# A decoder layer on one core: selection placed behind its scores, the factor behind its gate, and table products moved one stage earlier

### Which function is being tuned?

```python
# x [4, 512, 1024] -> 2048 tokens = 16 tiles of 128
x = x + attention(layernorm(x))                 # causal, 32 heads of 32
x = x + cross_attention(layernorm(x), ctx)      # 1601 keys, 8 groups of 4 heads, with a mask
x = x + ffn(layernorm(x))

def ffn(h):                                     # HID 1024, BOT 64, RDIM 48, 256 slots, K 8
    query = h @ Wq.T
    router_scores = (query @ Wr.T) @ (aux_keys @ Wr.T).T / sqrt(48) + log_rel
    top_scores, top_idx = top_k(router_scores, 8)
    attn = query . aux_keys[top_idx] / sqrt(64) + log_rel[top_idx]
    aux_out = softmax(attn) @ aux_values[top_idx] @ Wvd.T @ Wvu.T
    log_var = log1p(var(h)); norm_var = log_var / (mean(log_var) + 1e-6)
    learned = gelu(h @ Wu1.T + bu1) @ Wu2.T + bu2
    u = clip(norm_var * 0.5 + sigmoid(learned) * 2.5, 0, 5)
    gate = sigmoid(gate_w1 * clip((u - 0.5) / 1.5, 0, 1) + gate_bias)
    gate = where(gate < 0.05, 0, gate)
    return h + gate * aux_out
```

### Which lines change?

In stage e, the selection of tile t stands on DVE directly behind the scores of tile t, and no longer at the beginning of the next turn with the output halves inside it. On POOL the factor of a tile stands directly behind its own uncertainty and gate, before the uncertainty of the next tile; on ACT the tanh `learned` comes before the copy `lowered`. The tables' loads, the three products and the copies of the score tables move into the last iteration of stage d, in buffers that this iteration has done with, as does the normalisation of tile 0. The PSUM bank O of stage d is kept for the value product and for the turned weights of stage e. The three vectors (log_rel, bu1, wu2) are loaded at the beginning of stage e.

```diff
 # stage d, SyncE, in the last iteration
+                if it == last_it:
+                    sp.wait_ge(k_ready, ITS)
+                    sp.wait_ge(tr_done, filled(("last", QT - 2), last_it))
+                    sp.wait_ge(sum_ready, last_it * QT)
+                    ffn.load_tables(sp)
 # stage d, TensorE
             every(pe, body, last_it)
+            pe.wait_ge(mx_done, ITS * NB * 2)
+            ffn.route_product(pe, SC[:, 0, 0, :])
             for r in range(4):
                 values(last_it, QT - 1, last_it % 2, r)
+            ffn.route_keys(pe, SC[:, 0, 1, :])
             way_out(last_it, QT - 1, FLUSH, ITS)
+            ffn.value_product(pe)
 # stage d, ACT
             every(act, body, last_it)
+            ffn.route_copy(act, SC[:, 0, 0, :])
+            ffn.first_rows(act)
             copy_out(last_it, QT - 1)
+            ffn.key_copy(act, SC[:, 0, 1, :])
 # new in class Ffn
+    def route_product(self, pe, acc):
+        pe.wait_ge(self.tab_in, self.NTAB * 16)
+        self.nc.tensor.matmul(acc[0:RD, 0:NS], self.wrT, self.keysT, start=True, stop=True).then_inc(self.rk_done, 1)
+    def route_keys(self, pe, acc):
+        pe.wait_ge(self.rk_ready, 1)
+        self.nc.tensor.matmul(acc[0:BOT, 0:NS], self.wr, self.rk[:, :], start=True, stop=True).then_inc(self.m_done, 1)
+    def value_product(self, pe):
+        pe.wait_ge(self.av_in, self.NAV * 16)
+        for m in range(2):
+            for c in range(CC):
+                last = self.nc.tensor.matmul(self.O[:, m * BOT:(m + 1) * BOT],
+                                             self.avT[:, c * NS + m * P:c * NS + (m + 1) * P],
+                                             self.wvdT[:, c * BOT:(c + 1) * BOT], start=c == 0, stop=c == CC - 1)
+        last.then_inc(self.av_done, 1)
+    def first_rows(self, act):
+        act.wait_ge(self.early_in, self.NEARLY * 16)
+        act.wait_ge(self.coef_ready, 1)
+        self.nc.scalar.activation(self.hn0[:, :], self.X0[:, 0, :], ACT.Identity, bias=self.less[:, 0:1],
+                                  scale=self.rstd[:, 0:1]).then_inc(self.hn_ready, 1)
 # stage e, POOL
-            for t in range(NT + 1):
-                if inside(t):
-                    uncertain(t)
-                if inside(t - 1):
-                    factor(t - 1)
+            for t in range(NT):
+                uncertain(t)
+                factor(t)
 # stage e, TensorE
             rows_t(0)
-            route_tables()
             for t in range(NT + 2):
                 if inside(t):
                     project(t)
-                if t == 0:
-                    route_keys()
-                    value_tables()
                 if inside(t - 1):
                     weights_t(t - 1)
 # stage e, ACT
-            normal(0)
+            ffn.value_copy(act)
+            copy_t(0)
             normal(1)
-            copy_t(0)
-            route_tables()
+            constants_of()
...
                 if inside(t - 1):
+                    learned(t - 1)
+                if t == 0:
+                    up_weights()
+                if inside(t - 1):
                     lowered(t - 1)
-                if inside(t - 1):
-                    learned(t - 1)
 # stage e, DVE
-            def picked(t, between):
+            def picked(t):
                 dve.wait_ge(rs_ready, t + 1)
-                picks.mark(nc.vector.max(top[:, :], rs[:, 0, :]))
-                between(0)
-                picks.settle()
+                picks(nc.vector.max(top[:, :], rs[:, 0, :]))
...
-                between(1)
...
             for t in range(NT + 3):
-                def between(half):
-                    if inside(t - 3):
-                        out_half(t - 3, half)
-
-                if inside(t - 1):
-                    picked(t - 1, between)
-                else:
-                    between(0)
-                    between(1)
+                if inside(t - 3):
+                    out_half(t - 3, 0)
+                    out_half(t - 3, 1)
                 if inside(t):
                     biased(t)
                 if inside(t - 1):
                     learned(t - 1)
                 if inside(t):
                     cubed(t)
                     biased_scores(t)
+                    picked(t)
...
                 if inside(t - 1):
+                    low(t - 1)
                     weighed(t - 1)
-                    low(t - 1)
```

### What does the profiler show before the change?

How to read it: one execution, slowest core, us unless ns; L and a number is a source line. 1 busy time by engine, 2 the same in 40 slices (tenths; PEclk the granted TensorE clock), 3 DMA queues, 4 the chain that set the end, 5 groups by cost and what they waited for, 6 DMA issues and landing times. The chain is left out here.

```text
span 3143.8 us, 56845 instructions
## 1 busy us (share of the span) xinstructions
PE 2977.1 (95%) x20474; PEld 2222.6 (71%) x20474; DVE 2304.2 (73%) x5316; ACT 2131.3 (68%) x4024; POOL 464.0 (15%) x504
## 2 busy tenths in 40 slices
PE   7999999788998799699999999999999999999987
PEld 6887888656665578577777777777777777777654
DVE  6444443289998534688888988889888898888555
ACT  2111111189999410599999999999999999999754
POOL 1210121000000000112112121212121212121012
PEclk9999999899999899899999999999999999999998
DMA  5434343499899688312122222212121212121411
GB/s 181 138 121 148 101 141 107 101 238 223 215 223 218 200 256 258 97 39 63 46 57 50 52 57 80 60 42 66 36 68 34 68 35 68 35 68 24 111 62 61
DMA packets 333973, 333.99 MB, mean 106 GB/s; under 512 B 17728, under 2 KB 251776, under 8 KB 333312
## 3 DMA queue, kind: packets, MB, share of 16 engines
q1 hardware_dynamic: 333696, 330.35, 39.2%
HBM read 229.62 MB, written 100.66 MB: 105 GB/s over the span
## 5 line engine op out<-in xcount | busy, mean ns | idle before, releaser
L1205 ACT ACTIVATE d_prob<-d_prob,d_nmax 128x1608 f32<-128x1608 f32 x512 | 835.9, 1633 | 18.2 <-DVE d_nmax L1269 18.2
L1122 PE MATMUL d_T<-feed_ident,d_prob 128*128 128x128 f32 x6144 | 837.9, 273 | 1.4 <-ACT d_PT L1216 0.8
L1122 PEld LDWEIGHTS d_T<-feed_ident,d_prob 128*128 128x128 f32 x6144 | 732.9, 141 | 57.5 <-issue 11.9
L1216 ACT ACTIVATE d_PT<-d_T 128x512 f32<-128x512 f32 x1024 | 595.5, 593 | 150.1 <-PE d_T L1122 149.0
L1105 PE MATMUL d_SC<-cross_K,d_Q 128*128 128x402 f32 x2048 | 642.3, 395 | 16.4 <-DMA d_x<-x 15.4
L1269 DVE CUSTOM_DVE_ANT_0 d_prob<-d_SC,cross_mask 128x804 f32<-128x804 f32 x512 | 508.6, 993 | 187.1 <-PE d_SC L1105 187.1
L1269 DVE CUSTOM_DVE_ANT_0 d_prob<-d_SC,cross_mask,d_nmax 128x804 f32<-128x804 f32 x512 | 535.5, 1046 | 0.6 <-PE d_SC L1105 0.4
L1105 PEld LDWEIGHTS d_SC<-cross_K,d_Q 128*128 128x128 f32 x2048 | 309.3, 191 | 255.5 <-issue 129.0
L1144 PE MATMUL d_O<-d_PT,d_V 128*32 128x512 f32 x3072 | 408.7, 604 | 0.3 <-ACT d_PT L1222 0.3
L637 ACT ACTIVATE b_prob<-b_prob,b_nmax 128x128 f32<-128x128 f32 (+3 forms) x512 | 283.9, 556 | 135.6 <-DVE b_nmax L691 134.5
L1280 DVE COPY d_PT<-d_T 128x512 f32<-128x512 f32 x512 | 351.0, 686 | 4.6 <-PE d_T L1122 4.6
(11 more groups left out here) (175 smaller groups left out, 3907.9 us busy)
## 6 DMA issues: line engine op xcount, KB each, us to landing
cross_kraw<-in_ctxT SPq DMA_DIRECT2D x128, 201.0 KB, 3.9
a_wraw<-in_wqkvT SPq DMA_DIRECT2D x48, 512.0 KB, 6.0
qk_hi<-a_st_hi SPq DMA_DIRECT2D x64, 256.0 KB, 2.4
qk_lo<-a_st_lo SPq DMA_DIRECT2D x64, 256.0 KB, 2.3
b_Q<-qk_hi SPq DMA_DIRECT2D x64, 256.0 KB, 5.1
b_Q<-qk_lo SPq DMA_DIRECT2D x64, 256.0 KB, 6.4
b_K<-qk_hi SPq DMA_DIRECT2D x64, 256.0 KB, 8.0
b_K<-qk_lo SPq DMA_DIRECT2D x64, 256.0 KB, 8.5
```

The lines of the kernel that those rows point to most:

```text
L1122: last = nc.tensor.transpose(T[:, b, c * P:(c + 1) * P], prob[:, n % RING, (4 * g + c) * P:(4 * g + c + 1) * P], ident[:, :])
L1205: nc.scalar.activation(prob[:, n % RING, :], prob[:, n % RING, :], ACT.Exp, bias=nmax[:, s, 1, n:n + 1], scale=-1.0, accum_out=rsum[:, s, ...
L1216: nc.scalar.activation(PT[:, qt % 2, 4 * g:4 * g + 4, j * P:(j + 1) * P], T[:, slot_of(use), :].rearrange("p (c t) -> p c t", t=P), ACT.Co ...
```

### How fast was the old version?

| | |
|---|---|
| time, median of 3 runs | 3144.06 us (3138.87 to 3146.89) |
| profiled execution | 3145.6 us, span 3143.8 us |
| share of the span that PE / DVE / ACT / POOL are busy | 95% / 73% / 68% / 15% |
| stage e, from its first transfer to the end of the span | 2955.46 to 3143.8 us |
| mean granted TensorE clock | 0.98 of full speed |

### Faster or slower?

Faster: a run takes 1.2% less time than it did.

| | before | after |
|---|---|---|
| time, median | 3145.47 us (3138.87 to 3150.48, 4 runs) | 3108.05 us (3103.93 to 3111.03, 4 runs) |
| ratio after / before | | 0.9881 (95% interval 0.9857 to 0.9905) |
| span of the profiled execution | 3143.8 us | 3103.3 us |
| busy share PE / DVE / ACT / POOL | 95% / 73% / 68% / 15% | 96% / 74% / 69% / 15% |

By the medians the kernel is 37.4 us faster. 3112 us were predicted, with 3104 to 3123 as the range.

What follows compares the result with a forecast made beforehand. The prediction took a ring through ACT, DVE and POOL to bound the feed-forward, above TensorE's floor. Loop 22, start 6 and end 4 us sum to 32: 3144 - 32 = 3112 us, 8 times in 10 between 3104 and 3123.

Steps and rivals of the forecast that it cites:

- a ring through ACT, DVE and POOL sets the pace, and TensorE is the floor: Cross attention's end and feed-forward, from about 2937 us: a tile takes 10.10 us, TensorE busy 8.54, with gaps of 0.65 and 0.89.
- The floor: Feed-forward loop: with both gaps closed TensorE becomes the limit, at 8.65 us a tile.
- the 22 us for the loop: Feed-forward loop: 15 tiles, each 1.45 us shorter, 22 us less.
- The start: Feed-forward's start: products move to the cross attention's end, delaying it some 2 us, but tile 0 follows directly; net about 6 us less.
- The end: Kernel's end: 3 us off TensorE's 4.97 us wait for the last weights, and one factor fewer waited for; say 4 us less.
- The single us for the factor: Kernel's end: one factor fewer is waited for, the part of the 4 us beyond the 3 for the last weights.
- The three terms: Loop 22 us, feed-forward's start about 6 us and kernel's end 4 us less, 32 us in sum.
- The strongest way to the other side: Loop: packed TensorE's clock falls to 1.2 GHz, 17 us a tile, about 3240 us; held unlikely, any slowdown given 0.02.

### Why was the prediction right?

**The measured outcome.** The kernel went from 3145.47 to 3108.05 us. The main cause is the feed-forward's loop: its orders alone, put into the kernel before, took it to 3114.87 us. A turn, which is one tile, fell from 10.10 to 8.42 us, and that makes 24.9 of the 37.4 us that the profiled execution is shorter from the end of the cross attention on. The rest is 6.3 us at the feed-forward's start and 6.1 us at its end.

**The step "a ring through ACT, DVE and POOL sets the pace, and TensorE is the floor" was right.** A ring is a chain of waits that is back at its start one turn later. Before, one turn went round like this: the tanh `learned` of tile t-1 left ACT behind the copy `lowered`; POOL took it through the uncertainty and then the factor of tile t-2; DVE had waited 2.23 us for that factor with an output half, and the selection of the next tile stood in the middle of the output halves; the selection released the weights on ACT, behind them stood base (the rescaling of the tile in place), behind that the copy of the query, and TensorE waited 0.65 us for the first and 0.89 us for the last. From the query on the next scores, the next tanh and the next factor followed. The change cuts this ring twice. After it ACT waits 1.51 us for TensorE in each turn, where TensorE had waited for ACT. The Trainium skill, in "TensorE: Matmul & The Clock Gate", section "Architectural detail: the array is 16× 32×32, not 1× 128×128", says that ACT and DVE take their queues strictly in order; the trace agrees, since in the kernel before MATCH_REPLACE8 started at 3067.80 us, behind an output half that ran from 3067.07, with its input MAX8 done at 3064.83:

```profile
3064.41 0.42 DVE L1867 MAX8 e_top<-e_rs 128x8 f32<-128x256 f32 x1
...
3067.80 0.41 DVE L1870 MATCH_REPLACE8 e_rep<-e_top,e_rs 128x256 f32<-128x256 f32 x1
```

**What the prediction did not say is that either cut is enough.** With the changed kernel's factor put back to its old place, turns stayed at 8.42 us; with its selection put back, 8.42 us too; with each of the two moves alone, and ACT's old order, 8.42 us again. With all three undone they were 10.11 us and the kernel took 3141.18 us. The two moves are not two gains that add: each takes the wait for the factor out of the path to the next tile's scores. The selection's move lets the selection run before that wait, the factor's removes the wait. ACT's exchange of two steps alone brought 9.15 us, 0.96 us of the 1.69, since it only brings the tanh forward on the closed ring; with either move it brings nothing in a turn. Beyond the loop they do add a little: from the last tile's query to the end it took 20.71 us with all undone, 17.6 with ACT's exchange alone, 17.89 with the selection's move alone, 16.21 with the factor's, 14.65 with everything. Parts of these stretches ran at a low granted clock, so the differences are not the orders' alone.

**The floor was mis-sized, and the 22 us for the loop came out by luck.** The prediction took 8.65 us a turn, from 8.54 us of busy time, over 15 turns. Measured were 8.42 us. The tail of the projection adds to the busy time only where nothing follows at once: its 16 products are busy for 4.47 us in both kernels, but in the changed one the turning of the weights starts 4.30 us after their start. From the first tile's query to the third's nothing was gained (16.59 us before, 16.55 after), so 13 turns count: 13 x (10.10 - 8.42) = 21.8 us. A gain too small per turn and two turns too many cancelled. The other 3.1 us of the 24.9 are two turns of 11.67 us in the profiled execution of the kernel before, during which the granted clock was below full. The trace with all three orders undone has the same ring and no such turn, so the ring does not always bring them. How often they come was not measured; the six traces with turns of 8.42 us have none, and a granted clock of 1.00 from 2992 to 3086 us. A part of the loop's gain can be this.

**The start came out at 6.3 us, predicted 6, but by another sum.** The value product was expected to delay the end of the cross attention by 2 us. It takes 3.68 us there, and the next stage begins 4.43 us behind the last turning in place of 3.14, 1.3 us later; but the normalisation of tile 0 is done by then, and TensorE's first operation of the feed-forward comes 4.48 us behind that turning in place of 4.51. The 6.3 us are 2.0 between that operation and the first projection and 4.5 between the first projection and its query, less 0.2 for the first table products inside the cross attention. Of the 2.0, 1.1 are the table product that stood in front of the projection, and 0.9 are the first turnings of the feed-forward, at a granted clock of 0.50 before (the first line) and 1.00 after (the second):

```profile
2956.83 1.97 PE L1579 MATMUL e_T<-feed_ident,e_hn 128*128 128x128 f32 x8 [3.89 <-ACT e_hn L1693]
...
2953.89 1.06 PE L1640 MATMUL e_T<-feed_ident,feed_hn 128*128 128x128 f32 x8 [0.32 <-PEq L999]
```

Of the 4.5, 3.8 are the products behind the projection, and 0.7 the projection itself, 6.26 us after 6.95. The prediction put this projection at a granted clock of 0.80; that is the mean from 2955 to 2980 us, and over the projection it was 0.65 before and 0.73 after. So about 1.6 of the 6.3 us go with the clock, a term that the prediction did not have. In the kernel before, as in the one with the loop's orders alone, TensorE stood idle for 3.89 us in front of these turnings and the clock was low for some 10 us, from shortly before them on; in the seven traces with the products moved it stood idle for 0.32 us there, and the turnings took 1.06 us. The tables alone took the kernel to 3141.18 us and the loop's orders alone to 3114.87: 4.7 and 31.0 us by the medians, near the 37.4 of both.

**The end was mis-sized.** 4 us were predicted, 6.1 measured. TensorE's wait for the last weights fell by 3.35 us, from 4.97 to 1.62, near the 3 predicted. The single us for the factor stands against the other 2.7, which the runs do not divide. DVE's wait of 2.57 us for the last but one factor is gone, and the four last output products took 2.05 us at a granted clock of 0.50 before, 1.30 at 1.00 after. With the whole change and only the factor put back, the end is 2.05 us longer, in part at a clock of 0.50.

**The three terms all erred low:** 22, 6 and 4 us were predicted, 24.9, 6.3 and 6.1 measured in the two traces. Of the 5.4 us that the sum of 32 lacks to 37.4, 3.1 are the two long turns and 2.1 the end.

**The strongest way to the other side did not happen.** The prediction held it possible that TensorE, packed to 100%, falls to the lower level of its clock. Throughout the loop this would have shown as turns of 17 us. From 2980 to 3088 us the kernel after had a granted clock of 1.00, with TensorE busy 106.86 of 108 us.

### What carries over to other kernels?

When an engine that is the bottleneck by its busy time still shows short gaps in every turn, follow the ring that ends in the gap round all engines, and look for an operation that has its inputs long before it starts and stands behind a wait for something else: moving that one operation, or what it stands behind, opens the ring. Here one cut was enough, so a change with several should be taken apart before each is given a share; once the ring was below the floor, further cuts showed only at the end, where there is nothing to overlap. A product moved to the end of the previous stage is not paid where it fits beside the other engines' last steps, here 3.68 us of product for 1.3 us of a later stage start, and those are hidden by an input prepared ahead. Where TensorE stood idle between two stages, read the clock behind that gap before you put a time to the first operations.

### What did the runs show of the hardware?

The granted clock was low for a spell near the feed-forward's start in eight of the nine traces, but not at the same work and not for the same time. In the two with the products at the beginning of the feed-forward (the kernel before, and it with the loop's new orders) the spell lasted some 10 us, from 2955.6 and 2957.7 us on. In the kernel after, and in it with all three orders undone, it lasted some 3 us and fell on the first projection. With only the factor's or only the selection's place undone, and with each of these two moves alone, the first projection ran at full clock, and a spell of some 7 us came 17 us behind its start. With ACT's order alone there was none. Busy time per stretch, first of the kernel after, then of the one with only the factor's place undone:

```profile
2956.00:2958.00 2.00, 1.94 (x4) 1.35 (x5) 0.47 (x4) 1.14 (x2) 0.66 (x1) 0.57 0.92 240
2958.00:2960.00 2.00, 2.00 (x5) 1.20 (x4) 0.00 (x0) 1.70 (x3) 0.00 (x0) 0.58 1.17 328
2960.00:2962.00 2.00, 2.00 (x9) 1.33 (x7) 0.00 (x0) 1.84 (x5) 0.00 (x0) 1.00 1.15 192
```

```profile
2961.00:2967.00 6.00, 4.57 (x16) 2.96 (x16) 0.47 (x4) 4.72 (x10) 0.70 (x1) 1.00 1.07 257
...
2972.00:2976.00 4.00, 2.47 (x10) 1.34 (x8) 1.70 (x4) 3.97 (x7) 0.00 (x0) 1.00 1.11 277
...
2979.00:2982.00 3.00, 3.00 (x8) 1.68 (x7) 1.66 (x5) 1.06 (x5) 1.31 (x5) 0.50 1.11 302
2982.00:2984.00 2.00, 2.00 (x5) 1.22 (x5) 1.09 (x5) 2.00 (x5) 0.00 (x0) 0.50 1.16 292
```

The spell turned the turn that it fell into from 7.49 us (the kernel after) to 10.76. So two kernels with the same loop can differ by 3 us in one profile by where the spell falls, and what the moved products gained before the first tile's query was in part given back behind it in these four traces. The two levels are 1.2 and 2.4 GHz (0.50 and 1.00 in the rows), and the Trainium skill, in "TensorE: Matmul & The Clock Gate", Part 1, puts the lower one down to how busy TensorE has been recently. Here that agrees for the spell at 2979 us, with TensorE busy 2.47 of the 4 us from 2972. It is less plain for the kernel before, where the clock fell twice in the loop, at 3000 us and here, to 0.55:

```profile
3010.00:3112.00 102.00, 86.38 (x379) 56.58 (x378) 55.71 (x162) 57.91 (x135) 20.31 (x90) 1.00 0.14 56
3112.00:3118.00 6.00, 6.00 (x18) 3.75 (x17) 2.35 (x8) 2.10 (x6) 1.41 (x6) 0.55 0.05 16
```

TensorE had been busy 86.38 of 102 us, with no gap over 0.9 us in a turn, at a clock of 1.00. What set off this fall stays open. The packed loops of 8.42 us a turn had no fall in any of the six traces that have them, 94 us in each; this was seen, and not tried by itself.
